# Order of the last chunk's loads, register loads without checks, and result reads behind computed slot counts, in a routed FFN kernel

### Which function is being tuned?

```python
# x: (32, 128, 128), cond_512: (32, 64); 4096 tokens of 128 features
kx = modulated_linear(x, s, k_aff_w, k_aff_b, k_w, k_b)      # per batch weights
A = softmax(einsum('bnhd,bnjd->bnhj', kx, kx) / sqrt(8))     # 16 heads against 16 heads
hid = modulated_linear(einsum('bnhj,bnjd->bnhd', A, kx), s, o_aff_w, o_aff_b, o_w, o_b)
logits = hid @ Wr.T + br
topk_vals, topk_idx = top_k(logits, 2);  topk_w = softmax(topk_vals)
for e in range(8):
    cw = sum(topk_w * (topk_idx == e), axis=-1)
    y = gelu(hid @ W1[e].T + b1[e]) @ W2[e].T + b2[e]        # 128 -> 512 -> 128
    out = out + cw[:, None] * y
z = out + hid
return x + (z - mean(z)) * rsqrt(var(z) + 1e-12) * ln_w + ln_b
```

### What does the change do?

The register loads of SyncE and TensorE for tile and expert lose their bounds checks. `load_slot` is split into `load_tokens` and `load_weights`; the weights of slots 49 to 63 are all issued before the token tile of slot 49. VectorE works out, for each chunk, the last slot that holds a row of it (`count_needed`), as numbers of landings in each of the four turns. SyncE reads 16 such numbers into registers and waits on them: chunks 0 to 3 are read behind the slots that chunk 3 needs, 4 and 5 behind those of chunk 5, 6 behind its own, 7 behind its own.

```diff
@@ -52,6 +53,7 @@
     DEMOD_EPS, LN_EPS = 1e-8, 1e-12
     SCALE = 1.0 / math.sqrt(D)
     NOWHERE = 1.0
+    FAR = 65536.0
 
     def known(r):
@@ -144,6 +146,14 @@
         found = sb("found", [128, 2])
         slotno = sb("slotno", [128, LISTS, 2])
         slot_tab = sb("slot_tab", [128, LISTS, 2], i32)
+        turn_of = sb("turn_of", [128, NY])
+        last_row = sb("last_row", [128, C, E], i32)
+        last_tile = sb("last_tile", [128, C, E], i32)
+        needed = sb("needed", [128, C])
+        through = sb("through", [128, C, NY], i32)
+        rounds = sb("rounds", [128, C, NY], i32)
+        landed = sb("landed", [128, C, NY], i32)
+
         W1B = FF + Q
         xg = sb("xg", [128, NX, W])
         yb = sb("yb", [128, NY, F])
@@ -167,6 +177,10 @@
             m = n if n < LATE else n - len(late)
             return w1b[:, m % NB], m - NB
 
+        left = SF[:, :, :, :, :].rearrange("p j a h s -> p (j a h s)")
+        holds = left[:, 0:C * LISTS * E].rearrange("p (c r e) -> p c r e", c=C, r=LISTS)
+        shift = left[:, 1024:1024 + LISTS * E].rearrange("p (r e) -> p r e", e=E)
+        slot_of = left[:, 1280:1280 + C * E].rearrange("p (c e) -> p c e", e=E)
         spare = kT[:, :, :].rearrange("p j n -> p (j n)")
         stats = spare[:, 0:6 * B].rearrange("p (b k) -> p b k", k=6)
         mv = spare[:, 6 * B:8 * B].rearrange("p (b k) -> p b k", k=2)
@@ -191,7 +205,7 @@
                  "dif_ready", "prob_ready", "av_ready", "o_ps", "oT_ready", "z_ps", "zT_ready", "zt_ps", "z_ready",
                  "lg_ps", "gap_ready", "th_ready", "picked_ready", "rank_ps", "placed", "aimed", "weighed",
                  "slots_ready", "xg_ps", "xgT_ready", "h_ps", "h_ready", "y_ps", "y_ready",
-                 "res_in", "x_shifted", "dev_ready", "scaled", "fin_ready", "out_done", "dve_chain"]
+                 "res_in", "x_shifted", "needs_ready", "dev_ready", "scaled", "fin_ready", "out_done", "dve_chain"]
         s = {n: sem(n) for n in names}
         xT_in = [sem(f"xT_in{n}") for n in range(2)]
         scattered = [sem(f"scattered{c}") for c in range(C)]
@@ -227,16 +241,21 @@
                 sp.wait_ge(s["b2_kept"], 16)
                 load(b2p[0:P, :, :], b2d.rearrange("e a f -> a e f"), s["b2_placed"])
 
-                def load_slot(n):
+                def load_tokens(n):
 
                     p, r = home(n)
                     sp.wait_ge(s["slots_ready"], r + 1)
                     sp.wait_ge(scattered[chunk_of(r)], 16 * TOP * J)
                     if n >= NX:
                         sp.wait_ge(y_out[(n - NX) % NY], 16 * ((n - NX) // NY + 1))
-                    tile = sp.value_load(slot_tab[p:p + 1, r, 1:2], min_val=0, max_val=TILES - 1)
+                    tile = sp.value_load(slot_tab[p:p + 1, r, 1:2])
                     load(xg[:, n % NX], xs[bass.ds(tile * 128, 128), :], xg_in[n % NX])
-                    expert = sp.value_load(slot_tab[p:p + 1, r, 0:1], min_val=0, max_val=E - 1)
+
+                def load_weights(n):
+
+                    p, r = home(n)
+                    sp.wait_ge(s["slots_ready"], r + 1)
+                    expert = sp.value_load(slot_tab[p:p + 1, r, 0:1])
                     weights, used = up_weights(n)
                     if used is None:
                         sp.wait_ge(s["s_ready"], C)
@@ -247,11 +266,9 @@
 
                 def results_in(c):
 
-                    if c == 0:
-                        sp.wait_ge(s["o_ps"], J * (C + 1))
-                    last = K if c == C - 1 else TOP * J * (C - 1) + E - 1
                     for u in range(NY):
-                        sp.wait_ge(y_out[u], 16 * len(range(u, last, NY)))
+                        if c in until:
+                            sp.wait_ge(y_out[u], until[c][u])
                     rows = yd[c * 128 * J * TOP:(c + 1) * 128 * J * TOP, :]
                     load(yg[:, c], rows.rearrange("(p j t) f -> p j t f", j=J, t=TOP), y_in[c])
@@ -259,8 +276,22 @@
                     sp.wait_ge(s["fin_ready"], c + 1)
                     load(out[:, c * J:c * J + J], res[:, c], s["out_done"])
 
-                for n in range(K):
-                    load_slot(n)
+                for n in range(LATE):
+                    load_tokens(n)
+                    load_weights(n)
+                for n in range(LATE, LATE + len(late)):
+                    load_weights(n)
+                for n in range(LATE, K):
+                    load_tokens(n)
+                    if n >= LATE + len(late):
+                        load_weights(n)
+                sp.wait_ge(s["o_ps"], J * (C + 1))
+                sp.wait_ge(s["needs_ready"], 1)
+                until, done = {}, 0
+                for c in (C // 2 - 1, C - 3, C - 2, C - 1):
+                    until[done] = [sp.value_load(landed[0:1, c, u:u + 1], min_val=16,
+                                                 max_val=16 * len(range(u, K, NY))) for u in range(NY)]
+                    done = c + 1
                 for c in range(C):
                     results_in(c)
                 for c in range(C):
@@ -286,6 +317,7 @@
                 GP.iota(iota_e[:, :], [[1, E]], base=0, channel_multiplier=0, **exact)
                 GP.iota(region[:, :], [[CAP * 128, E]], base=0, channel_multiplier=0, **exact)
                 GP.iota(full[:, 0], [[CAP, E]], base=0, channel_multiplier=0)
+                GP.iota(turn_of[:, :], [[-1, NY]], base=int(FAR) - OFFSET * CAP + NY - 1, channel_multiplier=0, **exact)
                 target = zrow[:, :, :, F].bitcast(i32).rearrange("p (c j) t -> p c j t", j=J)
                 for c in range(C):
                     GP.iota(target[:, c], [[TOP, J], [1, TOP]], base=c * 128 * J * TOP, channel_multiplier=J * TOP)
@@ -657,6 +689,33 @@
                     V.tensor_tensor(out=slot_tab[:, n], in0=found[:, :], in1=slotno[:, n], op=ALU.add
                                     ).then_inc(s["slots_ready"], 1)
 
+                def count_needed():
+
+                    link(V.tensor_scalar(out=last_row[:, :, :], in0=base[:, :, :], scalar1=127.0, scalar2=None,
+                                         op0=ALU.add))
+                    link(V.tensor_scalar(out=last_tile[:, :, :], in0=last_row[:, :, :], scalar1=7, scalar2=None,
+                                         op0=ALU.logical_shift_right))
+                    link(V.tensor_tensor(out=shift[:, :, :], in0=first[:, 1:LISTS + 1], in1=full[:, 0:LISTS],
+                                         op=ALU.subtract))
+                    every = [128, C, LISTS, E]
+                    link(V.tensor_tensor(out=holds[:, :, :, :],
+                                         in0=full[:, 1:LISTS + 1].unsqueeze(1).broadcast_to(every),
+                                         in1=last_tile[:, :, :].unsqueeze(2).broadcast_to(every), op=ALU.is_ge))
+                    link(V.scalar_tensor_tensor(out=holds[:, :, :, :], in0=holds[:, :, :, :], scalar=-FAR,
+                                                in1=shift[:, :, :].unsqueeze(1).broadcast_to(every),
+                                                op0=ALU.mult, op1=ALU.add))
+                    link(V.tensor_reduce(out=slot_of[:, :, :], in_=holds[:, :, :, :].rearrange("p c r e -> p c e r"),
+                                         axis=AX.X, op=ALU.min))
+                    link(V.tensor_tensor(out=slot_of[:, :, :], in0=slot_of[:, :, :], in1=last_tile[:, :, :],
+                                         op=ALU.add))
+                    link(V.tensor_reduce(out=needed[:, :], in_=slot_of[:, :, :], axis=AX.X, op=ALU.max))
+                    link(V.tensor_tensor(out=through[:, :, :], in0=needed[:, :].unsqueeze(2).broadcast_to([128, C, NY]),
+                                         in1=turn_of[:, :].unsqueeze(1).broadcast_to([128, C, NY]), op=ALU.add))
+                    link(V.tensor_scalar(out=rounds[:, :, :], in0=through[:, :, :], scalar1=2, scalar2=None,
+                                         op0=ALU.logical_shift_right))
+                    V.tensor_scalar(out=landed[:, :, :], in0=rounds[:, :, :], scalar1=16.0, scalar2=None, op0=ALU.mult
+                                    ).then_inc(s["needs_ready"], 1)
+
                 def shift_residual(c):
                     if c == 0:
                         dve.wait_ge(s["res_in"], 16)
@@ -732,6 +791,7 @@
                 complete_last()
                 list_slots(C - 1)
                 list_slots(C)
+                count_needed()
                 for c in range(C):
                     shift_residual(c)
                 combine()
@@ -812,7 +872,8 @@
                     if n:
                         pe.wait_ge(s["xgT_ready"], n)
                     transpose(pxg, xg[:, n % NX, 0:F]).then_inc(s["xg_ps"], 1)
-                    expert_of[n] = pe.value_load(slot_tab[p:p + 1, c, 0:1], min_val=0, max_val=E - 1)
+                    expert_of[n] = nc.values_load(slot_tab[p:p + 1, c, 0:1], (mybir.EngineType.PE,), min_val=0, max_val=E - 1,
```

(1 more changed line is left out.)

### What did one profiled run look like?

How to read it: one execution, slowest core, us unless ns; L and a number is a source line. 1 busy time by engine, 2 the same in 40 slices (tenths; PEclk the granted TensorE clock), 3 DMA queues, 4 the chain that set the end, 5 groups by cost and what they waited for, 6 DMA issues and landing times.

```text
span 380.0 us, 7562 instructions
## 1 busy us (share of the span) xinstructions
PE 263.6 (69%) x2022; PEld 235.0 (62%) x2022; DVE 272.3 (72%) x499; ACT 221.4 (58%) x649; POOL 171.3 (45%) x168
## 2 busy tenths in 40 slices
PE   4125724755759988988997997799787999891000
PEld 2005604645648986976995997698677888791000
DVE  3679999999999989988998995942900000019996
ACT  3342351454468599588689756748563676670632
POOL 6000008308408736855874872786773444443000
PEclk9999955866958999999999998999998999996555
DMA  6999994101156176136527515623755666686016
GB/s 239 405 420 415 412 423 191 43 35 37 54 149 170 44 181 167 48 88 165 128 64 169 155 50 121 170 74 93 186 147 141 172 167 167 158 265 257 31 34 187
DMA packets 35219, 62.90 MB, mean 166 GB/s; under 512 B 5389, under 2 KB 18911, under 8 KB 34923
## 3 DMA queue, kind: packets, MB, share of 16 engines
q1 hardware_dynamic: 29851, 52.11, 45.4%
q0 software_dynamic: 4320, 8.47, 6.3%
q10 hardware_dynamic: 1008, 1.84, 1.4%
HBM read 34.33 MB, written 28.52 MB: 165 GB/s over the span
## 4 chain that ended last, share of the span: by engine, by line
DVE 34%; PE 24%; issue 12%; SPq 10%; ACT 10%; DMA 5%; POOL 3%; ACTq 0%; POOLq 0%
DVE av L574 8%; PE pH L825 6%; DVE prod L538 5%; PE pY L839 5%; SPq L209 5%; DVE SF L540 4%; PE pO L771 4%; PE pZ L771 4%; SPq L237 3%; SPq L239 3%; DMA xg<-xs 2%; ACT h L423 2%; DVE kT L676 2%; POOL xs L317 2%; DVE av L673 1%
## 5 line engine op out<-in xcount | busy, mean ns | idle before, releaser
L317 POOL DMA_INDIRECT xs<-zrow,row_x x64 | 78.9, 1233 | 96.6 <-DVE zrow L605 78.0
L323 POOL DMA_INDIRECT yd<-yb,xg x71 | 86.6, 1220 | 77.1 <-ACT yb L431 53.8
L839 PE MATMUL pY<-w2T,h 128*128 x568 | 76.9, 279 | 6.6 <-ACT yb L431 4.4
L423 ACT ACTIVATE h<-pH,w1b 128x128 f32<-128x128 f32 x224 | 64.6, 380 | 23.6 <-PE pH L825 23.6
L839 PEld LDWEIGHTS pY<-w2T,h 128*128 128x128 f32 x568 | 70.6, 195 | 9.1 <-issue 9.1
L574 DVE TENSOR_TENSOR av<-pair 128x2048 f32<-128x2048 f32 x32 | 71.2, 2287 | 0.3
L825 PE MATMUL pH<-xgT,w1b 128*128 128x128 f32 x448 | 65.7, 293 | 7.2 <-issue 3.7
L825 PEld LDWEIGHTS pH<-xgT,w1b 128*128 128x128 f32 x448 | 58.5, 204 | 13.5 <-issue 10.9
L672 DVE TENSOR_TENSOR av<-av 128x512 f32<-128x512 f32 x8 | 5.3, 668 | 64.8 <-DMA av<-yd 64.6
L771 PE MATMUL pO<-ident,av 128*128 128x128 f32 x256 | 35.8, 301 | 8.5 <-DVE av L574 8.5
L538 DVE TENSOR_TENSOR prod<-pX,pair 128x4608 f32<-128x4608 f32 x8 | 39.6, 4952 | 2.8 <-ACT pair L376 2.8
(11 more groups left out here) (135 smaller groups left out, 364.9 us busy)
## 6 DMA issues: line engine op xcount, KB each, us to landing
xs<-fill SPq DMA_DIRECT2D x21, 780.0 KB, 13.2
w1b<-in_w1s_dram SPq DMA_DIRECT2D x56, 258.0 KB, 2.9
xg<-xs SPq DMA_DIRECT2D x71, 65.0 KB, 2.4
av<-yd SPq DMA_DIRECT2D x8, 512.0 KB, 6.9
prod<-in_w1s_dram SPq DMA_DIRECT2D x8, 258.0 KB, 2.8
w2T<-in_w2t_dram SPq DMA_DIRECT2D x1, 2048.0 KB, 24.9
xall<-in_x_dram SPq DMA_DIRECT2D x1, 2048.0 KB, 28.9
out_dram<-av SPq DMA_DIRECT2D x8, 256.0 KB, 2.2
```

Source lines behind the costliest of these rows:

```text
L317: GP.indirect_dma_start(xs, index, zrow[:, c * J + j, t, :], None).then_inc(scattered[c], 16)
L323: GP.indirect_dma_start(yd, index, yb[:, n % NY, :], None, bounds_check=C * 128 * J * TOP - 1, oob_is_err=False).then_inc(y_out[n % NY], 16)
L423: last = A.activation(h[:, n % 2, q], pH[n % 2][:, 128 * q:128 * q + 128], ACT.Gelu, bias=weights[:, FF + q:FF + q + 1])
L839: PE.matmul(py, h[:, u, q], w[:, bass.ds(expert * (Q * F) + q * F, F)], start=q == 0, stop=False)
```

### How fast was the old version?

| What | us |
|---|---|
| median time | 382.18 |
| profiled execution: its time | 381.71 |
| profiled execution: its span | 380.0 |
| TensorE, VectorE, ScalarE, GpSimd busy | 263.6, 272.3, 221.4, 171.3 |
| second slot list ready (VectorE, start of its last instruction) | 270.64 |
| last scatter of tokens starts | 281.9 |
| first matmul behind it | 287.00 |
| reads of results issued, first and last | 336.1, 349.4 |
| VectorE idle before its first total (340.16) | 64.55 |
| SyncE waiting for the last results before chunk 7's read | 9.4 |
| granted TensorE clock, 284 to 300, 300 to 342, 350 to 380 | 0.89, 1.00, 0.50 |

### What was expected?

It took TensorE as the bound, then chunk 7 alone: 337.5 + 5.8 + 4.0 + 18.6 = 365.9 us of span, plus 1.7 gives 367.6; with scatters perhaps 1 to 2 us earlier it took 367 us, range 362 to 373.

### Did it help?

The kernel now needs 3.6% less time.

The changed kernel takes 366.54 us (median of four executions, 366.2 to 367.45) against 381.53 us for the kernel before on the same chip. Three of the four executions before took 378.64 to 382.18 us; the fourth, of 431.68, is an outlier, and the ratio is taken from the means without it. It is 0.9635, with a 95% interval of 0.9574 to 0.9696: 3.65% faster, about 14 us of these means and 15 us of the medians. The profiled execution has a span of 364.4 us instead of 380.0.

A forecast was written before the change was run, and what follows sets the result against it.

The forecast's parts named there:

- The loads lose 0.15 us or more of each 1.16, and SyncE's queue is through them near 315: SyncE's queue, last chunk: unchecked loads leave 29 loads behind the scatters, at most 34 us instead of 51, free near 315.
- The 16 register reads: SyncE's queue, behind its last loads: the new reads of landing numbers into registers cost an estimated 7 us.
- The new order fills SyncE's idle wait: SyncE's queue before the last chunk: 15 of 22 weight loads fall into the idle wait for the scatters.
- TensorE becomes the bound and ends near 337.5: TensorE, last chunk: 23 slots at 2.15 us plus the clock, about 51 us from 286, ending near 337.5 instead of 343.6.
- The 1 to 2 us for the clock: TensorE, last chunk: 1 to 2 us added to its slots for the clock, of which 0.89 was granted from 284 to 300.
- The end hangs on chunk 7 alone: End of the kernel: chunks 0 to 6 totalled under remaining matmuls; chunk 7's read 5.8 us behind the last, then 4.0 and 18.6.
- the rule of chunk 7: End of the kernel: TensorE's end, plus 5.8 us to chunk 7's read, 4.0 to land and 18.6 from its total on.
- 12 us of removed distance between chunk 7's read and its total: VectorE, chunk 7: the change mostly removes the 12 us by which chunk 7's total followed its own read.
- The rival, that the burst of 15 weight loads shares the DMA engines with the last scatters and makes TensorE start 8 to 10 us later: Start of last chunk: the 3.9 MB burst holds the token tiles; about 377 us, within 2%; that outcome had 0.05.

### Why was the prediction right in its time and wrong in part of its path?

The prediction gave 367 us, in a range of 362 to 373, for a change that measured 366.54 us (381.53 before). The time was right; the step that joined the mechanism to the end was not, and the sum came out only because two paths happened to lie close together.

**The main cause.** The kernel ends about 43 us after SyncE issues the first read of the results, since from there VectorE totals, normalises and finishes eight chunks without a pause. The change brought that read from 336.1 to 321.4 us. Eight kernels bear this out, though their times differ by 20 us:

| Kernel | first read issued | span | difference |
|---|---|---|---|
| before | 336.11 | 380.0 | 43.9 |
| full change | 321.37 | 364.4 | 43.0 |
| only checks removed, on both engines | 322.15 | 366.0 | 43.9 |
| checks removed on SyncE alone | 329.18 | 372.8 | 43.6 |
| full change, checks put back | 339.46 | 382.5 | 43.0 |
| full change, tiles and weights in turn | 331.10 | 374.1 | 43.0 |
| full change, old waits | 325.54 | 368.7 | 43.2 |
| full change, constants for the register reads | 319.32 | 363.2 | 43.9 |

What brought the read forward is the removal of the bounds checks. With that alone the kernel took 366.70 us (ratio 0.9599, 0.9558 to 0.9640), the same as with the full change (0.9635, 0.9574 to 0.9696). With the new order and the computed waits but the checks in place it took 384.48 us (1.0090, slower). The checks on both engines count: with those of SyncE alone removed it took 374.15 us (0.9769, 0.9716 to 0.9823).

**The loads lose 0.15 us or more of each 1.16, and SyncE's queue is through them near 315: right.** The pitch became 0.89 us, and the queue was through its loads at 311.9. The 16 register reads behind them were put at 7 us; they kept their checks and took 9.4 us, 0.58 each. So the two terms put the end of the queue at 322, and the first read was issued at 321.37; but the prediction did not use this as the time that sets the end. With constants in their place the first read came 2.1 us earlier and the kernel took 364.18 us.

**The new order fills SyncE's idle wait: right, and worth nothing clear on balance.** It takes 15 issues of 0.89 us, 13 us, out of the queue behind the scatters: with tiles and weights in turn the full change was 8.7 us slower by the medians (375.19 us). But those 13 us are partly spent on the register reads that came with it, and partly on a first tile held back. The last scatter of tokens had started at 277.6, yet the first token tile was issued at 284.85, behind the last weight load at 283.95. With only the checks removed it was issued at 280.58. With the new order but the old waits the kernel took 370.46 us (0.9700), more than with the checks alone removed (0.9599): order and computed waits only make up for each other's cost.

**TensorE becomes the bound and ends near 337.5: the number nearly right, its role wrong.** It began at 287.9, not 286, and ended at 338.2. Two terms were mis-sized against each other. The start was late by the weight loads. Against that, the slots came every 2.00 us (23 steps between the scatters at 293.38 and 339.37) where 2.15 was put. That goes with the checks that TensorE's own register loads had lost: with the checks put back on both engines the same 23 steps took 2.13 us each (303.35 to 352.30). The 1 to 2 us for the clock were right: the eight first matmuls took 2.05 us instead of 1.06, after 11.06 us of idleness, and the first slot 3.8 us instead of 2.0. The kernel before paid most of this too (2.05 us after 3.42 us of idleness, the slot 3.35 us). The prediction named the removed checks but priced only SyncE's. With SyncE's checks alone removed the kernel took 374.15 us: SyncE's queue is then through at 324.6, and the first read waits until 329.18 for a landing, since the slots come later.

**The end hangs on chunk 7 alone: wrong.** This is the step that failed. The prediction took it that chunks 0 to 6 would be totalled under the remaining matmuls, with chunk 7's read issued 5.8 us behind the last one, at 343.3. Instead the first total started at 324.99, only 13 us before TensorE's end, and VectorE had more than 20 us of totals and deviations before chunk 7. Its read was issued at 335.20, 3.0 us before TensorE's end: the computed waits don't count slots 67 to 70, which hold no rows for these inputs. VectorE came to it at 345.94, straight from chunk 6. The wrong bound gave 347.3 for that total (337.5 + 5.8 + 4.0) and the true one gave 345.94; the two paths lay 1.4 us apart, and so the sum, which adds 18.6 us behind it where 18.5 were measured, came out right by luck. Had the tile order been left alone, the rule of chunk 7 would have forecast an earlier end; the kernel with that order was 8.7 us slower, though TensorE ended at 334.6 there, 3.6 us earlier. What was called 12 us of removed distance between chunk 7's read and its total still stands at 10.7 us (335.20 to 345.94).

**The rival, that the burst of 15 weight loads shares the DMA engines with the last scatters and makes TensorE start 8 to 10 us later: half right, and small.** The 16 DMA engines were fully busy from 270 to 284 (share 1.00, against 0.62 before), but the last scatter was not late. The token tiles were held by some 4 us, in SyncE's issue queue. With the checks in place the same burst reached to 294.7, the first token tile came at 295.56, and the kernel was 0.9% slower than before.

The page "DMA: Bandwidth & Descriptors" of the Trainium skill, section "Issuing engines are not separate DMA queues", says that the sequencer's time to initiate a DMA is usually small relative to the DMA itself. The trace agrees for one DMA (0.33 us to issue, a median of 2.4 us for a token tile to land), but it is a case where that is no comfort: the landings overlapped, while 44 issues one behind the other took 50.6 us before (285.02 to 335.62) and 40.5 us with only the checks removed (280.58 to 321.09), and set the end.

The chain of waits could not settle this by itself. It named a landing, at 321.37, as what released the first read of the changed kernel. It was the landing of slot 60, for which that read doesn't wait; the register reads ended at the same moment. With the register reads replaced by constants, the first read was issued 2.1 us earlier, which showed it.

What stays open: the checks on TensorE were not removed alone, so their share without SyncE's is not known. In the kernel before, the first read followed the last load by 0.8 us without waiting for a landing, so faster slots alone could not have moved it; an earlier start of the last chunk could have.

### What carries over to other kernels?

When one queue issues both the last inputs and the first reads of the results, price its whole tail at the pitch of one issue, with every register load and check in it, and follow the engine that takes over behind it to the end: here each microsecond at the first read was a microsecond of the kernel, while TensorE's end moved freely. Look for bounds checks on every engine that loads registers, since two queues that take turns as the bound give their gain only when both get faster. And before crediting a new order, try the plain removal alone: here it gave the whole gain.

### What was not expected of the hardware?

- A checked register load on SyncE costs 0.58 us in a row of them (0.27 us the load, 0.15 us one register operation, 0.02 us the assertion, the rest gaps); between DMA issues, the check is worth 0.26 us of 1.15. The page "DMA: Bandwidth & Descriptors" of the Trainium skill, section "Latency and other measured facts", puts the floor of a `tensor_load` near 600 ns; the 16 loads from SBUF took 261 to 294 ns here, so that floor does not hold for them, and only with check and gaps did one come to 0.58 us.
- Two operations of 0.15 and 0.02 us on TensorE's queue, 71 times, cost the kernel some 6 to 7 us in company of the faster SyncE (ratios 0.9769 and 0.9599): in the traces, 2.3 us lie in the slots of the last chunk, 3.7 us in its later start (a part that varied between traces), and 1 us in a longer landing.
- The clock granted to TensorE was 0.80 from 270 to 284 and 0.75 from 284 to 300 in the full change, where TensorE had waited 11.06 us for the tile, against 1.00 and 0.89 before, where it had waited 3.42 us; the first slot took 3.8 us (288.36 to 292.15), against 3.35 before (287.75 to 291.10) and 2.0 for the slots that followed.
